# A dense matmul of unread result between the small matmuls of a delta-rule recurrence

## The diff under test

In each half step but the first of a turn, one bf16 matmul of the identity matrix (128 x 128) with the identity read three times over (384 moving columns) is put between the `first` of one chain and the `third` of the other: 31 in a turn, 62 in all. It writes the 384 columns of the PSUM bank of `ps_u` that `make_u` leaves free, and nothing reads them. `ps_u` becomes the first 128 columns of a tile of a full bank. No wait or semaphore is added or removed.

```diff
-    ps_u = [ph.ps(f"u{c}", [P, G, DH]) for c in range(CHAINS)]
+    ps_u_bank = [ph.ps(f"u{c}", [P, T]) for c in range(CHAINS)]
+    ps_u = [b[:, 0:G * DH].rearrange("p (b v) -> p b v", v=DH) for b in ps_u_bank]
+    warm = [b[:, G * DH:] for b in ps_u_bank]
...
+
+            def keep_warm(c):
+                mm(warm[c], k.ident16[:], k.ident16[:].unsqueeze(1).broadcast_to([P, 3, P]), start=True, stop=True)
             for g in range(turns):
                 for i in range(CHUNKS):
                     first(g, 0, i)
                     if i:
+                        keep_warm(0)
                         third(g, 1, i - 1)
                     make_u(g, 0, i)
                     first(g, 1, i)
+                    keep_warm(1)
                     third(g, 0, i)
                     make_u(g, 1, i)
                 third(g, 1, CHUNKS - 1)
...
-                nc.scalar.copy(u[c][:], ps_u[c][:]).then_inc(u_made[c], 1)
+                nc.scalar.copy(u[c][:], ps_u[c]).then_inc(u_made[c], 1)
```

## The program it belongs to

```python
def _delta_rule(q, k, v, beta):
    ...
    inv = solve_triangular(eye + A, jnp.broadcast_to(eye, A.shape), lower=True)
    u = inv @ v
    w = inv @ kb
    ...
    def step(S, xs):
        q_i, k_i, u_i, w_i = xs
        attn = jnp.where(tril, q_i @ jnp.swapaxes(k_i, -1, -2), 0.0)
        u_adj = u_i - w_i @ S
        o_i = q_i @ S + attn @ u_adj
        S = S + jnp.swapaxes(k_i, -1, -2) @ u_adj
        return (S, o_i)
    S, o = jax.lax.scan(step, S0, (qs, ks, us, ws))
    ...
```

## The kernel as it stood

| | us |
|---|---|
| median of 3 executions | 5708.88 |
| lowest, highest | 5700.28, 5713.86 |
| profiled execution, from its first to its last instruction | 5706.6 |
| recurrence's matmuls in it, first to last | 1840 to 2080 |
| mean granted TensorE clock over the whole | 0.857 of full |

### One profiled run, no edit

The page is one execution under the profiler, slowest core; times in us unless marked ns, Lnnn a source line. Parts: engine busy times, 40 slices in busy tenths (PEclk is TensorE's granted clock), DMA queues, the critical chain, the costliest instruction groups (busy, mean ns, idle before and its releaser), DMA issues. The chain is left out here.

```text
span 5706.6 us, 109341 instructions
## 1 busy us (share of the span) xinstructions
PE 4458.0 (78%) x39865; PEld 2811.5 (49%) x39865; DVE 3845.1 (67%) x9053; ACT 2405.8 (42%) x4553; POOL 1815.5 (32%) x2360
## 2 busy tenths in 40 slices
PE   4699999688860875676866589999565999788998
PEld 3122222366430874445744344544353777566776
DVE  6688888576867335886788467775685555575553
ACT  3478887410530124440022166666222444223443
POOL 2455554211437001331144344442343110262110
PEclk9699999888985568667977699999777999888999
DMA  1222222000341543000000222222000000000001
GB/s 43 52 44 50 51 54 37 6 2 9 131 146 44 154 104 77 33 22 11 1 0 0 36 54 57 55 58 35 1 0 20 1 0 0 1 1 1 0 0 30
DMA packets 211004, 202.78 MB, mean 36 GB/s; under 512 B 26115, under 2 KB 188543, under 8 KB 209967
## 3 DMA queue, kind: packets, MB, share of 16 engines
q1 hardware_dynamic: 210607, 197.46, 14.7%
HBM read 119.15 MB, written 72.88 MB: 34 GB/s over the span
## 5 line engine op out<-in xcount | busy, mean ns | idle before, releaser
L534 DVE TENSOR_REDUCE rotary_maxima<-rotary_ps_s 128x1 f32<-128x512 f32 x1024 | 644.1, 682 | 123.0 <-PE rotary_ps_s L697 121.2
L782 ACT ACTIVATE rotary_probs<-rotary_ps_s 128x512 f32<-128x512 f32 x1024 | 552.4, 596 | 133.0 <-PE rotary_ps_s L721 130.5
L534 DVE TENSOR_REDUCE alibi_maxima<-alibi_ps_s 128x1 f32<-128x128 f32 (+3 forms) x1024 | 451.3, 484 | 230.5 <-PE alibi_ps_s L705 223.8
L2209 DVE SCALAR_TENSOR_TENSOR x<-moe_ps_out,moe_weights,x 128x128 f32 (+1 forms) x1024 | 285.5, 344 | 460.8 <-PE moe_ps_out L2250 433.3
L2250 PEld LDWEIGHTS moe_ps_out<-w_moe_w,moe_hidden 128*128 128x128 f32 x4096 | 495.2, 192 | 108.7 <-issue 80.9
L2250 PE MATMUL moe_ps_out<-w_moe_w,moe_hidden 128*128 128x128 f32 x4096 | 500.6, 275 | 0.0
L2299 ACT ACTIVATE moe_hidden<-moe_ps_hidden,w_moe_b 128x512 f32<-128x512 f32 x512 | 345.5, 687 | 362.0 <-PE moe_ps_hidden L2237 350.3
L2237 PE MATMUL moe_ps_hidden<-moe_z,w_moe_w 128*128 128x512 f32 x1024 | 490.3, 602 | 0.0
L782 ACT ACTIVATE alibi_probs<-alibi_ps_s 128x512 f32<-128x512 f32 (+3 forms) x1024 | 394.6, 440 | 209.6 <-PE alibi_ps_s L729 207.2
L217 POOL TENSOR_TENSOR moe_rstd<-moe_meanvar,eps 128x4 f32<-128x4 f32 x64 | 12.8, 201 | 907.6 <-DVE moe_meanvar L190 907.6
L697 PE MATMUL rotary_ps_s<-rotary_k_stack,rotary_q_stack 64*128 64x512 bf16 x1024 | 250.7, 405 | 49.6 <-DMA rotary_k_stack<-rotary_parts 25.0
(11 more groups left out here) (489 smaller groups left out, 10416.4 us busy)
## 6 DMA issues: line engine op xcount, KB each, us to landing
rotary_parts<-rotary_part SPq DMA_DIRECT2D x96, 128.0 KB, 2.2
rotary_q_stack<-rotary_parts SPq DMA_DIRECT2D x192, 64.0 KB
rotary_k_stack<-rotary_parts SPq DMA_DIRECT2D x192, 64.0 KB
convolve_bands<-in_filters SPq DMA_DIRECT2D x192, 64.0 KB, 2.6
alibi_parts<-alibi_part SPq DMA_DIRECT2D x96, 128.0 KB, 2.2
alibi_q_stack<-alibi_parts SPq DMA_DIRECT2D x192, 64.0 KB
alibi_k_stack<-alibi_parts SPq DMA_DIRECT2D x192, 64.0 KB
delta_kq<-convolved SPq DMA_DIRECT2D x16, 512.0 KB, 3.6
```

The costliest lines, as they stand in the source:

```text
L534: v.tensor_reduce(maxima[:, blk, 2 * pair + two:2 * pair + two + 1], ps_s1[(j - 1 + u) % 3][:, 0:keys_of(blk)], AXIS.X, ALU.max).then_inc( ...
L782: nc.scalar.activation(probs[u % 8][:, 0:T - lo], ps_s2[(j - 2 + u) % 3][:, 0:T - lo], ACT.Exp).then_inc(s.exp_made, 1)
L2209: v.scalar_tensor_tensor(xb, ps_out[e % 2][:, b:b + 1, :], weights[par][:, b, e:e + 1], xb, ALU.mult, ALU.add).then_inc(s.added, 1)
```

## A guess before measuring

TensorE at half clock was taken to bound the recurrence; 62 dense matmuls at 0.32 us add 20 us, weight loads up to 6 more, giving 5729 to 5735 us with the clock unchanged. Predicted 5731 us, range 5643 to 5737.

## Timing with the edit

Run time stayed within half a per cent, up by 0.43%.

The kernel with the change takes 5728.62 us (median of 5; 5721.92 to 5733.54) against 5706.34 us before (median of 5): a ratio of 1.0043, 95% interval 1.0030 to 1.0055. It is slower by 22 us (17 to 31 by the interval).

A forecast was written before the change was run, and what follows sets the result against it.

The forecast's parts named there:

- TensorE bounds the recurrence at half clock: In the recurrence, TensorE was said to set the time, busy 47.37 of 50 us while 1.2 GHz is granted.
- The added time lies on the path: The dense matmul between `first` and `third` lengthens the path of a 3.34 us half step and removes nothing.
- The price: Streaming 384 columns costs 0.32 us, 62 times 20 us; partly exposed weight loads up to 6 us more.
- Whether the clock rises: In the recurrence, dense matmuls filling all rows a tenth of each half step were likelier too few; slower 0.47.
- The other side: In the recurrence, the clock doubles, half step 2.24 us instead of 3.34, saving 70 us, about 5650 us; faster 0.45.

## Review

### Why the prediction was right

The prediction was 5731 us, slower, and 5728.62 was measured. The main cause, shown by runs: the dense matmuls stand on the path that sets the end of the recurrence, and one per half step neither raises the TensorE clock nor holds it, so their price buys nothing. With them left out and the PSUM bank kept, the kernel took 0.9994 of the time before; the clock was 0.50 from the first to the last matmul of the recurrence, with them as without. That the total came within 3 us is in part luck, as the third point says.

- **TensorE bounds the recurrence at half clock.** Right. It was busy 216.5 of 234.4 us with 1.2 GHz granted throughout, and with the change 251.2 of 263.6 us, again at 1.2 GHz.
- **The added time lies on the path.** Right. With the PSUM bank alone changed and the dense matmuls left out the kernel took 0.9994 of the time before (0.998 to 1.0008), so the slowdown is theirs. Before the change a half step, from the first group of small matmuls of one chain to that of the other, took 3.34 us, and the path named for it was 1.70 for that group, 1.07 for the next and 0.69 until the added state releases the following one. These add up to 3.46, not 3.34: the 0.12 are an overlap of the first two groups that the prediction passed over, and the change took most of it away. The 0.69 stayed as it was, 0.69 with the change.
- **The price, 0.32 us each for streaming 384 columns and up to 0.1 for the weights, 20 to 26 us in all.** The total agreed in part by luck. The half step grew by 0.59 us, not 0.32 to 0.42. The streaming was right: dense matmuls in a row began 0.32 us apart. The Trainium skill, page "TensorE: Matmul & The Clock Gate", section "Back-to-back issue gap", gives N / 1.2 ns for the gap between single matmuls of N columns at the lower clock; for 384 columns that is 320 ns, an estimate from the page, and the traces agree with 0.32 us. What was missing is most of a fixed part. With 32 columns in place of 384 the half step still grew by 0.30 us: 0.03 for the columns, the weight load of 0.10 us, wholly exposed, a gap of 0.07 ahead of it, and 0.09 because the following group of small matmuls could no longer load its first weights while the one before it ended. Over 62 half steps 0.59 us is 36.6 us. The stage grew by only 29, chiefly because TensorE stood idle 5.6 us less in it (12.4 us, from 17.9), mostly in pauses for which the profile names no releaser; why they shrank stays open. The execution grew by 22 us, with an interval of 17 to 31 that holds the 29 too. The prediction had neither most of the fixed part nor the shorter pauses, and the two partly cancelled.
- **Whether the clock rises: held slightly more likely not to, since small matmuls fill 32 of 128 rows and the dense one a small part of the time.** Right, and for the rows shown but for one rival. Four dense matmuls per half step left the clock at 0.50 as well (5802.6 us against 5701.2 before). A burst of 24 in a row raised it to 1.00, and it fell back after two half steps with one dense matmul each (5735.2 us). Forty-eight matmuls on 32 rows in a row, about 15 us without a gap, never raised it (5757.4 us); three quarters of the columns they read were all zero, so zeros in place of rows are the rival that is left. Twelve dense matmuls per half step did raise it (5769.9 us against 5699.2 before). The Trainium skill, same page, section "What's actually happening", says that the clock follows how busy TensorE has been recently. By this case's rows, busy can't be the busy time of the profile: TensorE was busy 47.4 of 50 us at 0.50 in the recurrence, and 5.7 of 10 us at 1.00 in the convolution, whose matmuls use 128 rows.
- **The other side, 5650 us with the clock up and a half step of 2.24 us.** It didn't come about, and it was priced too well. At the full clock a half step with its dense matmul took 2.55 us: the group of 32 small matmuls that begins it went from 1.80 to 1.03 us, not to 0.85, and the group behind the dense matmul from 0.94 to 0.56. The part that falls to VectorE hardly shrank, as the prediction had it: 0.65 us at the full clock against 0.69. The saving against 3.33 us would have been 0.78 us in each of 62, 48 us at most and not 70, before any wait for loads.

What stays open: that the number of rows alone decides was tried only with 32 and 128 rows in a burst, with 128 columns of weights. What 64 rows or fewer weight columns do was not tried, nor 32 rows of data without zeros, nor five dense matmuls at each place, nor another place for the dense matmul. Why TensorE's pauses were shorter with the change isn't known either.

### What to carry to other kernels

A TensorE that the profile calls busy can still run at 1.2 GHz: here it was busy 47.4 of 50 us, with matmuls on 32 rows of the array; look at the granted clock of the stage, not at the busy share. Filler matmuls to raise it have to be priced on the path, with the weight load and the lost overlap of the neighbours' weight loads and not by their columns alone, and tested at more than one dose: here one and four per half step bought nothing, and the dose that did raise the clock, twelve, lengthened the half step from 3.33 to 4.33 us. What is left to look for is a way to use more rows in the small matmuls themselves, which was not tried.

### What the runs showed of the hardware

- A stream of matmuls on 32 rows of the identity, 0.32 us each without a gap for about 15 us, left the granted clock at 0.50; the same on 128 rows raised it at 1842.0, having begun at 1836.3.
- From 1.2 to 2.4 GHz small float32 matmuls of 32 moving columns gained less than double, counted as the profile's instructions: 32 of them with 64 weight columns took 1.80 us and then 1.03 (56 and 32 ns each), 32 on the four row groups in turn 0.94 and then 0.56.
- One 128-row matmul between groups on 32 rows kept the next group from loading its weights until it had streamed: 0.33 us of idle weight load with 384 columns, and with 32 columns 0.03 (1907.22 + 0.11 to 1907.36).
- Of dense matmuls of 384 columns in a row, each took 0.32 us at 1.2 GHz; at 2.4 GHz it was 0.16 us, by the growth of the half step from 2.55 to 4.33 us with eleven more of them.
